# Transformer layer on eight cores: load order, conditioning matmuls and staging of the opening part rewritten

### What does this kernel compute?

```python
xn = _layernorm(x, ln1_w, ln1_b)
t_attn = t_emb @ wt_attn + bt_attn                 # 512 -> 1024
shift_a, scale_a = jnp.split(t_attn, 2, axis=-1)
xn = _modulate(xn, shift_a, scale_a)               # x * (1 + scale) + shift
q, k, v = (xn @ wq + bq), (xn @ wk + bk), (xn @ wv + bv)   # split in heads
scores = jnp.einsum('bhqd,bhkd->bhqk', q, k) / math.sqrt(hd)
attn = jax.nn.softmax(scores, axis=-1)
out = jnp.einsum('bhqk,bhkd->bhqd', attn, v)
x = residual + (out @ wo + bo)
xn = _layernorm(x, ln2_w, ln2_b)
t_ffn = t_emb @ wt_ffn + bt_ffn
shift_f, scale_f = jnp.split(t_ffn, 2, axis=-1)
xn = _modulate(xn, shift_f, scale_f)
h = jax.nn.gelu(xn @ w1 + b1, approximate=False)
x = residual + (h @ w2 + b2)
```

### Which lines change?

- `wt_attn` and `wt_ffn` tiles become the stationary operand (128 x 128) and the two conditioning columns move: 16 matmuls of two columns for each half, each with a result of its own, and VectorE sums the four parts. The row copies and the transposes go.
- SyncE issues the loads in another order; the two biases come as single rows that a matmul with a row of ones spreads, and the FFN's conditioning weights are loaded in pass 0, slots 1 and 5.
- The FFN's conditioning is computed in pass 0, slots 11 to 14, 19 and 20, in the bank that transposes use; its sums are in slots 15 and 21.
- Head group two of batch element 0 gets a staging of its own, and is evicted in slots 47 and 48 rather than 54 and 55.
- The number of warm-up matmuls goes from 15 to 28.

```diff
-        W_PIECES = [("k", 0), ("q", 0), ("v", 0), ("k", 1), ("q", 1), ("v", 1), ("o", 0), ("o", 1)]
-
-        W_SPLIT_AT = {36: ("v", 0), 41: ("k", 1), 45: ("q", 1), 47: ("v", 1), 48: ("o", 0), 49: ("o", 1)}
+        W_PIECES = [("k", 0), ("q", 0), ("v", 0), ("k", 1), ("v", 1), ("q", 1), ("o", 0), ("o", 1)]
+
+        W_SPLIT_AT = {36: ("v", 0), 41: ("k", 1), 45: ("v", 1), 49: ("q", 1), 51: ("o", 0), 54: ("o", 1)}
...
-        FIRST = {("v", 0): [44, 44, 45, 45], ("k", 1): [46] * SUB, ("q", 1): [47] * SUB, ("v", 1): [56, 57, 59, 61]}
+        FIRST = {("v", 0): [44, 44, 45, 45], ("k", 1): [46] * SUB, ("q", 1): [47] * SUB, ("v", 1): [49, 50, 51, 52]}
...
             if b == -1 and n == 1 and kind in "kq":
-                return 54 + (kind == "q")
+                return 47 + (kind == "q")
...
-                         56: [(1, 4)], 60: [(1, 5)], 61: [(1, 6)], 62: [(1, 7)]},
+                         52: [(1, 4)], 56: [(1, 5)], 60: [(1, 6)], 62: [(1, 7)]},
...
-        WARM_UP = 15
+        WARM_UP = 28
...
-        CONDITION_AT = {slot: (1 - i // KD, i % KD) for i, slot in enumerate((49, 51, 52, 54, 55, 57, 58, 60))}
-        T_COPY_AT, T_TURN_AT, MODULATION_AT = {55: 1, 61: 0}, {62: 1, 63: 0}, 63
...
+        WT_LOAD_AT = {1: 1, 5: 0}
+        CONDITION_AT = {11: (1, [0]), 12: (1, [1]), 13: (1, [2]), 14: (1, [3]), 19: (0, [0, 1]), 20: (0, [2, 3])}
+        SCALE_AT, SHIFT_AT = 15, 21
+        MOD_BANK = [[ps[7], ps[6]], [ps[6], ps[6]]]
...
+        def staging_for(bb, g):
+            return staging_second if (bb, g) == (0, 1) else staging
...
-                    last = pe.matmul(T_BANKS[i][h][0:NB, :], condT[:, k, :], wt_raw[i][h][:, k, :],
-                                     start=(k == 0), stop=(k == KD - 1))
+                    for f in range(KD):
+                        last = pe.matmul(MOD_BANK[i][h][:, (k * KD + f) * NB:(k * KD + f + 1) * NB],
+                                         wt_raw[i][h][:, k, f * P:(f + 1) * P], condT[:, k, :], start=True, stop=True)
...
+                                if b == 0 and when > min(CONDITION_AT):
+                                    pe.wait_ge(t_summed, 3)
+                                if b == 0 and when > max(CONDITION_AT):
+                                    pe.wait_ge(t_summed, 4)
...
-                        if b == -1 and tau in CONDITION_AT:
-                            h, k = CONDITION_AT[tau]
-                            condition(1, h, k)
-                        if b == -1 and tau in T_TURN_AT:
-                            turn_condition(1, T_TURN_AT[tau])
+                        if b == 0 and tau in CONDITION_AT:
+                            h, ks = CONDITION_AT[tau]
+                            if ks[0] == 0:
+                                pe.wait_ge(neg_copied, 4 - h)
+                            for k in ks:
+                                condition(1, h, k)
...
+                for i in range(2):
+                    pe.wait_ge(bias_landed[i], DMA)
+                    pe.matmul(ps[2 + i][:], ones_row[0:1, :], bias_rows[0:1, i, :], start=True, stop=True).then_inc(bias_spread, 1)
                 pe.wait_ge(cond_landed, DMA)
-                for h in (1, 0):
-                    for k in range(KD):
-                        condition(0, h, k)
-                        if (h, k) == (0, 0):
-                            turn_condition(0, 1)
+                for k in range(KD):
+                    condition(0, 1, k)
                 pe.wait_ge(z_done, TT)
                 for f in range(KD):
...
-                    if f == 0:
-                        turn_condition(0, 0)
+                for k in range(KD):
+                    condition(0, 0, k)
...
+                    def summed(h):
+                        parts_of = MOD_BANK[i][h][:, 0:KD * KD * NB].rearrange("p (k f b) -> p f b k", k=KD, f=KD)
+                        dve.wait_ge(t_ready, 2 * i + 2 - h)
+                        dve.tensor_reduce(t_sum[:, i, h], parts_of, AX.X, ALU.add).then_inc(t_summed, 1)
+                        dve.wait_ge(t_summed, 2 * i + 2 - h)
+                        return t_sum[:, i, h]
...
+                        if b == 0 and tau in WT_LOAD_AT:
+                            if WT_LOAD_AT[tau]:
+                                wait(sp, w_lo_done, W_PIECES.index(("v", 1)) + 1)
+                            else:
+                                for h in range(HG, 2 * HG):
+                                    wait(sp, stack_landed[h], 3 * DMA)
+                            load_condition(1, wt_ffn, WT_LOAD_AT[tau])
...
-                load_condition(0, wt_attn)
+                W_IN = {"k": wk, "q": wq, "v": wv, "o": wo}
+                load_condition(0, wt_attn, 1)
+                for i, bias in enumerate((bo, b2)):
+                    sp.dma_start(bias_rows[0:1, i, :], bias.rearrange("(a d) -> a d", a=1)).then_inc(bias_landed[i], DMA)
+                load_weight("k", 0)
+                load_weight("q", 0)
                 sp.dma_start(vec[:], vecs).then_inc(vec_landed, DMA)
-                W_IN = {"k": wk, "q": wq, "v": wv, "o": wo}
-                for n, h in (("k", 0), ("q", 0), ("k", 1), ("q", 1)):
-                    sp.dma_start(w_raw[n][:, h], W_IN[n][h]).then_inc(w_landed[n, h], DMA)
-                sp.wait_ge(t_ready, 2)
-                for n, h in W_PIECES:
-                    if n in "kq":
-                        continue
-                    sp.dma_start(w_raw[n][:, h], W_IN[n][h]).then_inc(w_landed[n, h], DMA)
-                sp.dma_start(bo_b[:], bo.rearrange("(a d) -> a d", a=1).partition_broadcast(P)).then_inc(bias_landed, DMA)
-                sp.dma_start(b2_b[:], b2.rearrange("(a d) -> a d", a=1).partition_broadcast(P)).then_inc(bias_landed, DMA)
-
-                load_condition(1, wt_ffn)
+                load_condition(0, wt_attn, 0)
+                for n, h in W_PIECES[2:]:
+                    if n == "o" and h == 0:
+                        sp.wait_ge(t_ready, 1)
+                    load_weight(n, h)
```

More of the change, by code:

```diff
@@ L106, in conditioned_layer @@
     staging = sb("staging", [P, 4, T])
+    ones_row = sb("ones_row", [1, P])
     bo_b = sb("bo_b", [P, D])
@@ L131, in conditioned_layer @@
     rows = at("rows", [P, 2, T], u_place)
+    bias_rows = at("bias_rows", [1, 2, D], u_place)
     ROW = 96
@@ L137, in conditioned_layer @@
     wt_raw = [[at(f"wt_raw_attn{h}", [P, KD, D], p_place + h * 4 * TILE) for h in range(2)],
-              [at(f"wt_raw_ffn{h}", [P, KD, D], xnT_place + h * 4 * TILE) for h in range(2)]]
+              [at(f"wt_raw_ffn{h}", [P, KD, D], xnT_place + (1 - h) * 4 * TILE) for h in range(2)]]
     w_raw = {"k": at("w_raw_k", [P, 2, KD, HALF], pf_place), "q": at("w_raw_q", [P, 2, KD, HALF], halves_place),
-             "v": at("w_raw_v", [P, 2, KD, HALF], p_place), "o": at("w_raw_o", [P, 2, KD, HALF], p_place + 4 * TILE)}
-    recip_b = sb("recip_b", [P, T])
-    t_rows = [[at(f"t_rows_attn{h}", [NB, D], attnT_place + h * TILE) for h in range(2)], [xt, recip_b]]
+             "v": at("w_raw_v", [P, 2, KD, HALF], xnT_place), "o": at("w_raw_o", [P, 2, KD, HALF], p_place + 4 * TILE)}
+    staging_second = at("staging_second", [P, 4, T], xnT_place + 4 * TILE)
     sums = sb("sums", [HG * 16, T // 16])
@@ L167, in conditioned_layer @@
         ACC, HB, TB = ps[0:4], ps[4:6], ps[6:8]
-        vec_landed, cond_landed, bias_landed = sem("vec_landed"), sem("cond_landed"), sem("bias_landed")
+        vec_landed, cond_landed, bias_landed = sem("vec_landed"), sem("cond_landed"), [sem(f"bias_landed{i}") for i in range(2)]
+        row_ones_done, bias_spread, bias_copied = sem("row_ones_done"), sem("bias_spread"), sem("bias_copied")
         wt_landed = [[[sem(f"wt_landed{i}_{h}_{k}") for k in range(0, KD, 2)] for h in range(2)] for i in range(2)]
@@ L473, in attend @@
                         if n == 0:
-                            wait(pe, mod_done, 2)
+                            wait(pe, mod_done, 1)
                         if kt == 0:
@@ L551, in one_pass @@
                             else:
+                                if kind == "x" and b == 0 and n == 0:
+                                    pe.wait_ge(t_summed, 4)
                                 rows_done, rows_of, turned = ((z_done, xz, x_turned) if kind == "x"
@@ L577, in _ @@
                     pe.matmul(ps[7][:, 0:P], ident[:], ident[:], start=True, stop=True)
+                pe.wait_ge(row_ones_done, 1)
+                for i in range(2):
+                    pe.wait_ge(bias_landed[i], DMA)
+                    pe.matmul(ps[2 + i][:], ones_row[0:1, :], bias_rows[0:1, i, :], start=True, stop=True).then_inc(bias_spread, 1)
                 pe.wait_ge(cond_landed, DMA)
-                for h in (1, 0):
-                    for k in range(KD):
-                        condition(0, h, k)
-                        if (h, k) == (0, 0):
-                            turn_condition(0, 1)
+                for k in range(KD):
+                    condition(0, 1, k)
```

(51 more changed lines are left out.)

29 lines of the change are left out of this document (6 added, 23 removed).

### What does the profiler show before the change?

One profiled execution on the slowest core, in us unless ns is written; L12 is line 12 of the kernel. 1 busy time (PEld: TensorE's weight loads), 2 busy tenths in 40 slices (PEclk: granted clock), 3 DMA queues, 4 the chain that ended last, 5 costly groups with the idle time before them and its releaser, 6 DMA issues.

```text
span 482.1 us, 7476 instructions; the slowest of 8 cores (473.8 to 482.1 us)
## 1 busy us (share of the span) xinstructions
PE 440.0 (91%) x1926; PEld 322.0 (67%) x1926; DVE 310.6 (64%) x440; ACT 251.9 (52%) x456; POOL 140.0 (29%) x113
## 2 busy tenths in 40 slices
PE   5876799998899999999996958999998999999997
PEld 4254146676667756777663636788887888888885
DVE  2351358989997886868889885746448665433433
ACT  0353027788888887788778845532213533343310
POOL 5158001353132324935347341131067000000000
PEclk9899599999999999999999889999999999999999
DMA  7799344252505255341613131653211355233102
GB/s 188 250 203 237 84 97 124 45 129 52 126 20 114 54 112 154 71 108 32 131 29 113 33 89 24 181 170 88 78 54 44 97 168 174 88 107 112 44 1 87
DMA packets 28536, 49.54 MB, mean 103 GB/s; under 512 B 6608, under 2 KB 6736, under 8 KB 28496
## 3 DMA queue, kind: packets, MB, share of 16 engines
q1 hardware_dynamic: 28496, 49.08, 38.6%
HBM read 29.92 MB, written 2.10 MB: 66 GB/s over the span
## 4 chain that ended last, share of the span: by engine, by line
PE 63%; DVE 11%; issue 8%; DMA 6%; ACT 6%; SPq 4%; DVEq 0%; ACTq 0%
PE ps L501 16%; PE st_pair L607 8%; PE s_pair L607 8%; PE s_pair L532 5%; PE ps L445 4%; PE ps L397 4%; DMA stack<-staging 4%; PE st_pair L523 3%; PE ps L455 3%; PE ps L483 3%; PE ps L485 3%; DVE neg_max L913 3%; PE st_pair L419 2%; ACT p_full L747 2%; PE ps L419 2%
## 5 line engine op out<-in xcount | busy, mean ns | idle before, releaser
L1072 POOL TENSOR_TENSOR p_lo<-p_full,p_hi 128x512 fp32r<-128x512 f32 x48 | 67.0, 1396 | 153.8 <-ACT p_full L747 153.6
L913 DVE TENSOR_REDUCE neg_max<-s_pair 128x2 f32<-128x1024 f32 x64 | 77.9, 1218 | 38.9 <-PE s_pair L532 38.5
L740 ACT ACTIVATE p_hi<-st_pair 128x512 fp32r<-128x512 f32 x128 | 76.9, 600 | 29.4 <-PE st_pair L523 27.8
L747 ACT ACTIVATE p_full<-st_pair 128x512 f32<-128x512 f32 x128 | 76.4, 597 | 0.0
L874 DVE TENSOR_TENSOR p_lo<-p_full,p_hi 128x512 fp32r<-128x512 f32 x80 | 59.9, 762 | 5.2 <-ACT p_full L747 5.2
L1006 DVE CAST p_hi<-p_full 128x512 fp32r<-128x512 f32 x32 | 16.0, 501 | 62.9 <-PE s_pair L607 59.1
L532 PE MATMUL s_pair<-stack 96*128 96x512 f32 x128 | 43.8, 424 | 13.4 <-DMA stack<-staging 7.9
L523 PE MATMUL st_pair<-stack 97*128 97x512 f32 x128 | 53.3, 416 | 1.2 <-ACT p_full L747 1.2
L665 ACT ACTIVATE w_ring<-raw 128x512 fp32r<-128x512 f32 x58 | 35.7, 627 | 34.9 <-PE s_pair L607 26.2
L786 ACT ACTIVATE p_full<-ps,vec 128x512 f32<-128x512 f32 x32 | 21.9, 684 | 60.9 <-PE ps L501 60.9
L483 PE MATMUL ps<-p_hi,v_op 128*65 128x512 f32 x120 | 48.9, 408 | 1.7 <-ACT u_sb L695 1.0
(11 more groups left out here) (138 smaller groups left out, 597.4 us busy)
## 6 DMA issues: line engine op xcount, KB each, us to landing
raw<-w SPq DMA_DIRECT2D x64, 256.0 KB, 2.9
stack<-staging SPq DMA_DIRECT2D x96, 128.0 KB, 2.4
halves<-u_sb SPq DMA_DIRECT2D x56, 64.0 KB, 2.0
wt_raw_attn<-wt_attn SPq DMA_DIRECT2D x4, 512.0 KB, 9.9
wt_raw_ffn<-wt_ffn SPq DMA_DIRECT2D x4, 512.0 KB, 18.9
xz<-x_part SPq DMA_DIRECT2D x2, 1024.0 KB, 6.1
xz<-x_part SPq DMA_DIRECT2D x2, 512.0 KB, 5.2
w_raw_k<-wk SPq DMA_DIRECT2D x2, 512.0 KB, 14.3
```

The source lines that it names most:

```text
L740: act.activation(r(p_hi[:, tau % 4, :]), ST[tau % 2][:], ACT.Exp, scale=SCALE)
L747: act.activation(p_full[:, tau % 4, :], ST[tau % 2][:], ACT.Exp, scale=SCALE).then_inc(exp_done, 1)
L913: dve.tensor_reduce(neg_max[:, h // 2 % 2, h % 2, s:s + 2], s_pair[:], AX.X, ALU.max, negate=True).then_inc(max_done, 1)
L1072: pool.tensor_tensor(r(p_lo[:, kt, :]), p_full[:, kt, :], p_hi[:, kt, :], ALU.subtract).then_inc(split_pool, 1)
```

### How long did it take before?

| | before |
|---|---|
| time, median of 3 runs | 483.67 us (482.88 to 485.88) |
| the profiled execution | 484.77 us |
| its span on the slowest core | 482.1 us (cores 473.8 to 482.1) |
| TensorE busy | 440.0 us (91%) |
| TensorE weight loads | 322.0 us (67%) |
| VectorE busy | 310.6 us (64%) |
| ScalarE busy | 251.9 us (52%) |
| GpSimd busy | 140.0 us (29%) |
| HBM read, written | 29.92 MB, 2.10 MB |

### What happened to the run time?

Run time went up by 2.1%.

| | after |
|---|---|
| time, median of 4 runs | 494.68 us (491.73 to 497.88) |
| ratio to the kernel before (483.27 us over 4 runs) | 1.0206, 95% interval 1.0165 to 1.0247 |
| the profiled execution, its span on the slowest core | 491.73 us, 489.5 us (cores 482.3 to 489.5) |

The change makes the kernel about 2% slower, 10 us by the ratio. The profiled execution was the shortest of the four, so the trace shows some 7 of the 10 us. The ratios leave out executions in which the cores of a die ran slower at a lower granted clock: one of six in the fourth experiment (527.15 us), and two of the thirteen of the kernel before beside the last two.

What follows compares the result with a forecast made beforehand. The prediction took the opening to run on one chain: conditioning, layer norm, projections, stacking copies, scores. It summed 483.7 - 15 (opening) + 4.5 (attention) to about 473 us, range 466 to 479.

Steps and rivals of the forecast that it cites:

- 15 us gained in the opening: Opening: scores start 11 us earlier and the eight first score steps take 4 us less, 15 us in all.
- 4.5 us lost in attention: First attention pass: the FFN's conditioning costs some 4 us on TensorE and 0.5 us of VectorE's sums.
- The modulation would come at 20.3 us, 4 us earlier: Opening: 4 MB at 267 GB/s land near 17.5 us, so the first modulation is ready near 20.3 us, not 24.15.
- The 2.8 us from that landing to the modulation: Opening: small matmuls and sums between the last attention conditioning piece, near 17.5 us, and the modulation, near 20.3 us.
- The score steps would start 11 us earlier, as the stacking copies no longer queue: End of the opening's projections: copies start during them, 2.5 MB ahead gone (9.4 us), scores near 40 rather than 51.2 us.
- The score steps would be 4 us shorter without the FFN's conditioning: Opening's eight first score steps: about 2 us each without FFN conditioning, 18 us instead of 21.8 us.
- The 0.3 us of handing over: Opening's score steps: part of a 2 us step, beside a 0.49 us score pair and a 1.24 us maximum.
- The FFN's conditioning would cost 4.5 us in attention: First attention pass: 32 weight loads of 150 ns with two-column matmuls, some 4 of 4.8 us remain; sums add 0.5.
- The 0.5 us for VectorE's sums: First attention pass: VectorE's sums for the moved FFN conditioning add 0.5 us.
- The strongest way to the other side: Small matmuls cost 0.4 us in attention (13 us), shared bank waits, clock halves in first scores: 485 us; slower: 0.04.

Runs made afterwards that it cites:

- the fourth experiment: The changed kernel with 8 in place of the 32 matmuls of the FFN's conditioning in attention, three quarters of that product left out: 488.12 us, ratio 1.0055.

### Why was the prediction wrong?

The prediction was 473 us, from 15 us gained in the opening and 4.5 us lost in attention; the kernel took 494.68 us, 1.0206 times the kernel before. The main cause is what was done to the two conditionings. The FFN's moved from between the score matmuls, where TensorE without it waited 1.16 to 1.58 us a step, into attention, where TensorE had next to no time free (28.33 of 30 us busy before); the attention's became matmuls of two columns with a 128-column weight load each, and through the first group of them the clock fell from 1.00 (14 to 15 us) to 0.50 (16 to 24 us, slowest core). With the attention's conditioning alone put back the kernel took 488.8 us, 5.5 us less than the change by the ratios; with the FFN's put back too, and all else of the change kept, it took 482.06 us, 0.995 times the kernel before (0.9931 to 0.9969).

- **The modulation would come at 20.3 us, 4 us earlier.** This is the step that failed. It came at 29.2 us (median of the cores; 23.2 us before). The forecast let the last conditioning weights land at 17.5 us, 4 MB at a steady 267 GB/s, and took nearly all of the work on TensorE as hidden behind the loads. Both were wrong. The 2.8 us from that landing to the modulation were an estimate that no row shows. The last piece landed at 19.9 us on the slowest core (15.9 us before), as key and query weights went in front of it. But TensorE was later still: on the slowest core its warm-up ended at 9.9 us, it waited for the bias rows until 12.27 us, spread them until 14.2 us, did the first group of conditioning in 6.11 us and the transposes of x in 3.5 us, and began the second group at 23.8 us, for another 6.63 us. From 15 to 39 us it ran at half clock there (0.54 over 15 to 16 us, 0.50 from then on), 0.2 us for each of 64 passes (32 matmuls, two passes each); on six of the eight cores the clock came back for most of the second group, which took 3.7 to 4.1 us there (on core 2 the clock was 1.00 over 22 to 25 us). The two-column form explains 2.1 of the 6.0 us: with the attention's conditioning alone put back the modulation came at 27.1 us. The other 3.9 us stayed, and 3.0 us of them are a first conditioning matmul at 14.4 us in place of 11.4 us, behind the bias rows. The bias rows and the load order were not run alone, so what they cost in the total is open.
- **The score steps would start 11 us earlier, as the stacking copies no longer queue.** The mechanism was right: before, the last projection ended a median 4.7 us ahead of the scores, and now nothing lies between. But the 11 us were 4 of the modulation and 7 of the copies, read on the slowest core, where that pause was 7.9 us. On the median core only 4.7 us were there to be had, the later modulation took them, and the scores started 0.8 us earlier.
- **The score steps would be 4 us shorter without the FFN's conditioning.** They took the 18 us that were forecast, but from 19.4 us on the median core, not from the 21.8 us of the slowest. Little of that comes from moving the conditioning: with both conditionings put back they took 17.9 us, and 17.5 us with only the attention's put back. TensorE has that time free, as it waits for VectorE's maximum, 1.16 to 1.58 us a step in the change. The 0.3 us of handing over are near what the kernel before has there: 0.09 us from a score pair to its maximum at 71.60 us, and 0.24 us from that to the next pair. With the dense matmuls gone the clock was 0.52 from 59 to 73 us, and the first four attention slots went from 5.8 to 8.8 us, which the sum had at nothing. With five useless matmuls behind each score pair the clock was 1.00, those slots took 5.1 us, and the kernel 490.48 us, 4 us less than the change.
- **The FFN's conditioning would cost 4.5 us in attention.** Right in kind, too small: slots 4 to 28 went from 39.0 to 45.2 us. The 32 loads were counted once each, at 0.15 us; the trace has 64 passes, a load and a matmul each, eight in 0.79 us, so 6.3 us at full clock, and TensorE, 94% busy there before, could absorb next to nothing. With a quarter of these matmuls left (the other products left out) the kernel took 488.12 us and slots 4 to 28 40.5 us. A load of 128 columns stands in the trace with 0.192 us (median of the 64 there), and a whole pass took 99 ns at a clock of 1.00 and 207 ns at 0.50. The 0.5 us for VectorE's sums stand in no row; the two of the kernel after took 0.18 us each.
- **The strongest way to the other side** named 0.4 us for a small matmul in attention, which no row shows, a halved clock in the first scores, and 485 us. The clock did halve (0.52 over 59 to 73 us), and the small matmuls cost 0.2 us each (two passes); what it lacked was the conditioning of the opening.

The remaining 3 of the 10 us aren't in the profiled execution, which was the shortest of the four, and stay open.

### What carries over to other kernels?

Where a piece of work stands counted for more here than how long it holds its engine. Sixteen 512-column matmul passes between the score steps cost at most 0.5 us there, as TensorE waits in between (1.16 to 1.58 us a step in the change), while 32 two-column matmuls with their 64 weight loads cost 6.2 us in a stage that TensorE bounds (28.33 of 30 us busy before). For TensorE the two forms are about the same work: half of a conditioning took 3.2 us in two-column matmuls and 3.60 us in 512-column ones, both at a clock of 1.00. So work is best moved into a stage where its engine waits. It can be worth a trial to fill such waits with dense matmuls: between the score steps they went with a clock of 1.00 in place of 0.52 and with 5.1 us in place of 8.8 us for the four slots behind, while in the opening's conditioning such a filler left it at 0.50 over 17 to 26 us, and the kernel took 498.56 us. When a load order is improved, follow the new chain through the engine that uses the loads, in program order: here a 2 KB row, its matmuls and the transposes stood in front of the first modulation.

### What did the runs show of the hardware?

- On the slowest core of the kernel with 40 warm-up matmuls TensorE was busy for all of 6 to 24 us (6.00 of 6.00 us in each of three windows). The granted clock was 1.00 over 6 to 16 us, 0.68 over 16 to 17 us and 0.50 over 17 to 24 us. The 128 x 128 matmuls ended at 13.15 us, matmuls with one row of weights followed, and two-column matmuls with 128-column loads from 14.99 us on. With the attention's conditioning as rows and 28 warm-up matmuls the clock fell before any conditioning, in the matmuls with one row (1.00 over 12.4 to 13 us, 0.50 over 14 to 15 us). What lowers it is not shown.
- In one execution of the kernel with filler in the opening, the same mix of two-column matmuls and 128 x 128 filler ran at a clock of 1.00 on core 5 (31 to 37 us; 0.95 us for eight two-column passes) and of 0.50 on cores 4 and 7 (31 to 41 us; 1.71 us for eight). So the mix alone doesn't settle the clock; what does stays open.
- A two-column pass took 0.099 us at a clock of 1.00 (0.79 us for eight) and 0.207 us at 0.50 (6.63 us for 32). The load of 128 columns in it had a median of 192 ns at 1.00 and of 333 ns at 0.50 (16 to 31 us).
- The float32 matmuls that aren't marked as rounded stood in the trace as two matmuls each, with a weight load for each: x56 for the 28 warm-up matmuls of the kernel after, x4 for the 2 of the bias rows (L588), x32 for the 16 two-column matmuls of a half (L427). The 12 of a projection, which are marked, stood as x12 (L445), and the 16 transposes of x as 16 (L597).
- A load of 128 columns had a median of 185 ns with one row and of 192 ns with 128 rows (duration ns min/median/max, first and last start us, form; both at a clock of 1.00):

```profile
L588 PEld LDWEIGHTS s_pair<-bias_rows,ones_row x4: 182/185/185, 12.2 to 13.2; 1*128 1x128 f32 x4
L427 PEld LDWEIGHTS ps<-condT,wt_raw_ffn x64: 188/192/193, 87.4 to 108.7; 128*128 128x128 f32 x64
```
